# Two graph attention layers: four buffers for the split edge weights, adjacency loaded for each phase, residual sums by DMA

**Profiler page.** One profiled execution on the slowest core, in us unless ns is written; L12 is line 12 of the kernel. 1 busy time (PEld: TensorE's weight loads), 2 busy tenths in 40 slices (PEclk: granted clock), 3 DMA queues, 4 the chain that ended last, 5 costly groups with the idle time before them and its releaser, 6 DMA issues.

```text
span 1903.8 us, 38522 instructions
## 1 busy us (share of the span) xinstructions
PE 1818.4 (96%) x13952; PEld 1746.8 (92%) x13952; DVE 1734.2 (91%) x2915; ACT 1249.3 (66%) x2993; POOL 657.0 (35%) x1018
## 2 busy tenths in 40 slices
PE   5899999999999999999999999999999999999997
PEld 3899999989999899998999999999999989999897
DVE  5889989898998989989899998999989899898997
ACT  4657657685666856667576675777657676576754
POOL 1523506244151532506234062441615325162000
PEclk9899999999999999999999999999999999999999
DMA  6642210263112721136211461114601345000101
GB/s 148 74 45 46 24 35 29 40 120 48 37 32 37 138 29 43 37 56 112 23 46 34 64 114 12 48 40 72 110 1 54 49 93 75 18 7 12 45 23 34
DMA packets 58365, 100.12 MB, mean 53 GB/s; under 512 B 3904, under 2 KB 49728, under 8 KB 54080
## 3 DMA queue, kind: packets, MB, share of 16 engines
q0 software_dynamic: 4608, 33.56, 17.9%
q1 hardware_dynamic: 53568, 64.11, 10.7%
HBM read 181.40 MB, written 16.91 MB: 104 GB/s over the span
## 4 chain that ended last, share of the span: by engine, by line
PE 79%; DVE 14%; ACT 3%; issue 3%; DMA 0%; SPq 0%; DVEq 0%; ACTq 0%
PE acc L784 22%; PE acc L786 21%; PE acc L785 21%; PE ps_w L746 11%; DVE g_lo L401 6%; DVE g_full L386 4%; PE ps_h L734 3%; ACT g_hi L648 2%; PE acc L746 1%; PE ps_h L767 1%; DVE expy L490 1%; DVE stat L415 1%; DVE xres L495 1%; ACT wh L637 1%; ACT acc_sb L667 0%
## 5 line engine op out<-in xcount | busy, mean ns | idle before, releaser
L784 PE MATMUL acc<-v_hi,g_hi 128*128 128x258 f32 x4096 | 1206.6, 295 | 54.2 <-DVE g_lo L401 53.4
L786 PE MATMUL acc<-v_hi,g_lo 128*128 128x258 f32 x4096 | 1159.4, 283 | 0.0
L785 PE MATMUL acc<-v_lo,g_hi 128*128 128x258 f32 x4096 | 1157.2, 283 | 0.0
L648 ACT ACTIVATE g_hi<-g_full 128x1024 fp32r<-128x1024 f32 x512 | 542.1, 1059 | 581.9 <-PE acc L786 535.2
L784 PEld LDWEIGHTS acc<-v_hi,g_hi 128*128 128x128 f32 x4096 | 775.0, 189 | 81.4 <-DVE g_lo L401 76.3
L785 PEld LDWEIGHTS acc<-v_lo,g_hi 128*128 128x128 f32 x4096 | 776.6, 190 | 2.2
L786 PEld LDWEIGHTS acc<-v_hi,g_lo 128*128 128x128 f32 x4096 | 774.3, 189 | 0.0
L386 DVE SCALAR_TENSOR_TENSOR g_full<-beta_b,r_col,adj_t 128x512 f32<-128x512 f32 x1024 | 738.6, 743 | 7.7 <-DVE alone L466 0.3
L401 DVE TENSOR_TENSOR g_lo<-g_full,g_hi 128x1024 fp32r<-128x1024 f32 x512 | 624.5, 1220 | 114.5 <-ACT g_hi L648 99.7
L344 POOL TENSOR_TENSOR vareps<-moment,eps 128x1 f32<-128x1 f32 (+1 forms) x244 | 123.5, 506 | 769.1 <-DVE moment L421 766.6
L746 PE MATMUL ps_w<-wcat,hcol 128*128 128x258 f32 x960 | 248.3, 381 | 0.0
(11 more groups left out here) (60 smaller groups left out, 1084.9 us busy)
## 6 DMA issues: line engine op xcount, KB each, us to landing
adj_t<-in_adj POOLq DMA_DIRECT2D x32, 1024.0 KB, 13.2
xres<-in_x SPq DMA_DIRECT2D x32, 512.0 KB, 11.0
out_x<-xres SPq DMA_DIRECT2D x32, 512.0 KB, 5.3
beta_b<-beta_rows SPq DMA_DIRECT2D x16, 768.0 KB, 4.2
x_in<-in_x SPq DMA_DIRECT2D x96, 128.0 KB, 2.0
beta_b<-beta_rows SPq DMA_DIRECT2D x16, 256.0 KB, 3.6
wcat<-in_L_gnn_W SPq DMA_DIRECT2D x2, 256.0 KB, 6.9
g_full<-in_L_gnn_a SPq DMA_DIRECT2D x2, 256.0 KB, 7.8
```

The source lines that it names most:

```text
L648: nc.scalar.activation(g_hi[:, s % GS, :, :], g_full[:, s % GS, :, :], ACT.Copy).then_inc(g_hi_made, 1)
L784: nc.tensor.matmul(acc[t][:, 0:FW], hi, v_hi[:, kt, :], start=(kt == 0), stop=False)
L785: nc.tensor.matmul(acc[t][:, 0:FW], hi, v_lo[:, kt, :], start=False, stop=False)
L786: ins = nc.tensor.matmul(acc[t][:, 0:FW], lo, v_hi[:, kt, :], start=False, stop=(kt == T - 1))
```

**Old kernel.**

- median of 3 runs: 1905.93 us
- the profiled execution: 1905.82 us
- its span: 1903.8 us
- TensorE matmul busy: 1818.4 us (96%)
- VectorE busy: 1734.2 us (91%)
- ScalarE busy: 1249.3 us (66%)
- GpSimd busy: 657.0 us (35%)
- an adjacency load, 1024 KB, issue to landing: 13.2 us (32 of them)
- mean DMA rate: 53 GB/s

**Computes.**

```python
# layer 0
h = jnp.maximum(_layernorm(x, axis=-1), 0.0)
Wh = h @ W0;  f1, f2 = Wh @ a1, Wh @ a2
e = leaky_relu(f1[:, :, None] + f2[:, None, :], 0.2)
e = jnp.where(adj == 0, -1e9, e)
x = x + softmax(e, axis=-1) @ Wh
# layer 1: the same with its own weights, masked with -9e15, and ELU on the result
x = x + elu(softmax(e, axis=-1) @ Wh)
```

**Patch.**

- `g_hi` and `g_lo` get four buffers (`GS = 4`); `g_full` keeps two (`GF = 2`). The room comes from the adjacency, which is held for one phase instead of two graphs: it is loaded for every phase (64 loads of 1 MB instead of 32), each chunk when that chunk's place is free.
- ScalarE's rounding copy of a step stands ahead of the four copies of the accumulators. Two of the four PSUM accumulators get a second bank, used in odd chunks, and the last pair of tiles takes the accumulators in the order 2, 3, 0, 1.
- The residual is added by a DMA with an accumulating write, from `expy` (now four tiles) to `xres`, issued by GpSimd. In layer 0, ScalarE writes the scaled result to `expy`; in layer 1, VectorE forms min(exp, 1) - 1 for two tiles at a time, then max(acc * rden, that) for each tile. The copy of the mean into rows without neighbours stays as it was.
- The maximum over nodes is taken with a diagonal matrix and one multiplication by ones in place of a transpose, a reduction and a spread.
- The projection of the next phase is one step later; its inputs have eight buffers instead of four, its normalised rows three instead of two.

```diff
-    XS = 4
-    GS = 2
+    XS = 8
+    GF = 2
+    HS = 3
+    GS = 4
     LAG = 7
+    LAST = (2, 3, 0, 1)
+    ADJ_OWN = {4: 2, 10: 3}
+    ADJ_NEXT = {15: 0, 20: 1}
...
-        adj_t = sb("adj_t", [P, 2, NC, T, CH], U8)
+        adj_t = sb("adj_t", [P, NC, T, CH], U8)
...
+        acc_odd = [pb(f"acc_odd{t}", [P, 512]) for t in range(2)]
+        def bank(c, t):
+            return acc_odd[t] if t < 2 and c % 2 else acc[t]
...
+            def chunk_add(ph, c):
+                if ph.layer == 0:
+                    pool.wait_ge(z_made, 16 * ph.graph + 4 * c + 4)
+                    wait(pool, res_loaded[c], 16 * ph.graph)
+                else:
+                    pool.wait_ge(elu_made, 16 * ph.graph + 4 * c + 4)
+                pool.dma_start(xres[:, ph.parity, TC * c:TC * c + TC, :], expy[:, :, :],
+                               accum_op=ALU.add).then_inc((out_added if ph.layer else x1_added)[c], 16)
...
+                    late, at = before(ph, s // NQ)
+                    if late is not None and s % NQ == (7 if late.layer else 5):
+                        chunk_add(late, at)
+                    if s in ADJ_OWN:
+                        wait(pool, g_made, COLS * ph.p + 2 * s)
+                        adj_load(ph.graph, ADJ_OWN[s])
+                    if ph.next is not None and s in ADJ_NEXT:
+                        pool.wait_ge(g_made, COLS * ph.p + 2 * s)
+                        adj_load(ph.next.graph, ADJ_NEXT[s])
...
-                if q in (4, 5) and ph.layer == 0:
...
-                        nc.vector.scalar_tensor_tensor(out=row, in0=acc_sb[:, t, 0:F], scalar=rden[:, t:t + 1],
-                                                       in1=row, op0=ALU.mult, op1=ALU.add).then_inc(x1_made, 1)
-                if q in (5, 7) and ph.layer == 1:
...
+                if q in (5, 6) and ph.layer == 1:
+                    lot = (2 * q - 10, 2 * q - 9)
+                    dve.wait_ge(exp_made, j + lot[1] + 1)
+                    both = expy[:, lot[0]:lot[0] + 2, :]
+                    nc.vector.tensor_scalar(both, both, 1.0, -1.0, ALU.min, ALU.add).then_inc(low_made, 2)
+                    dve.wait_ge(low_made, j + lot[1] + 1)
                     for t in lot:
...
+                        nc.vector.scalar_tensor_tensor(
+                            out=expy[:, t, :], in0=acc_sb[:, t, 0:F], scalar=rden[:, t:t + 1], in1=expy[:, t, :],
+                            op0=ALU.mult, op1=ALU.max).then_inc(elu_made, 1)
...
+            def chunk_scale(ph, c, q):
                 j = 16 * ph.graph + 4 * c
...
+                late, at = before(ph, c)
+                act.wait_ge(rden_made, NC * ph.p + c + 1)
+                if q == 3 and late is not None:
+                    act.wait_ge((out_added if late.layer else x1_added)[at], 16 * (late.graph + 1))
+                for t in (2 * q - 6, 2 * q - 5):
+                    if ph.layer == 0:
+                        nc.scalar.activation(expy[:, t, :], acc_sb[:, t, 0:F], ACT.Copy,
+                                             scale=rden[:, t:t + 1]).then_inc(z_made, 1)
+                    else:
+                        nc.scalar.activation(expy[:, t, :], acc_sb[:, t, 0:F], ACT.Exp,
+                                             scale=rden[:, t:t + 1]).then_inc(exp_made, 1)
...
             def phase(ph):
                 for s in range(STEPS):
                     c, q = s // NQ, s % NQ
                     late, at = before(ph, c)
+                    edge_high_ahead(ph, s)
                     if q == 0 and late is not None:
                         acc_keep(late, at)
-                    edge_high_ahead(ph, s)
```

More of the change, by code:

```diff
@@ L56, in gat_kernel @@
     FV = F + 1
-    XS = 4
-    GS = 2
+    XS = 8
+    GF = 2
+    HS = 3
+    GS = 4
     LAG = 7
+    LAST = (2, 3, 0, 1)
+    ADJ_OWN = {4: 2, 10: 3}
+    ADJ_NEXT = {15: 0, 20: 1}
     TILE_AT = {1 + (6 * t) // 5: t for t in range(T)}
     REDUCE_AT = max(TILE_AT) + 4
-    FACTOR_AT = REDUCE_AT + 1
-    EXP_AT = FACTOR_AT + 2
+    LEVEL_AT = REDUCE_AT + 2
+    EXP_AT = LEVEL_AT + 1
     SPREAD_AT = EXP_AT + 1
@@ L97, in gat_kernel @@
         beta_b = sb("beta_b", [P, N])
-        g_full = sb("g_full", [P, GS, 2, CH])
+        g_full = sb("g_full", [P, GF, 2, CH])
         g_hi = sb("g_hi", [P, GS, 2, CH], F32R)
@@ L105, in gat_kernel @@
         wh_mean = sb("wh_mean", [P, 2, FV])
+        alone = sb("alone", [P, TC], U8)
         acc_sb = sb("acc_sb", [P, TC, FW])
-        expy = sb("expy", [P, 2, F])
+        expy = sb("expy", [P, TC, F])
         beta_r = sb("beta_r", [T, P])
@@ L120, in gat_kernel @@
         fmax = sb("fmax", [P, 1])
-        fmax_top = sb("fmax_top", [1, 1])
+        diag = sb("diag", [P, P])
         fmax_all = sb("fmax_all", [P, 1])
@@ L158, in gat_kernel @@
         reduced = sem("reduced")
-        fmax_turned = sem("fmax_turned")
-        top_made = sem("top_made")
-        top_spread = sem("top_spread")
+        fmax_spread = sem("fmax_spread")
         fmax_made = sem("fmax_made")
@@ L170, in gat_kernel @@
         mean_kept = sem("mean_kept")
+        fix_steps = sem("fix_steps")
         beta_stored = sem("beta_stored")
@@ L182, in gat_kernel @@
         acc_kept = sem("acc_kept")
[L183 to L187, removed]
+        rden_made = sem("rden_made")
+        z_made = sem("z_made")
+        exp_made = sem("exp_made")
+        low_made = sem("low_made")
+        elu_made = sem("elu_made")
+        x1_added = [sem(f"x1_added{c}") for c in range(NC)]
+        out_added = [sem(f"out_added{c}") for c in range(NC)]
         block = ctx.enter_context(nc.Block())
@@ L261, in store @@
             def store(graph, parity, c):
-                sp.wait_ge(out_made, 16 * graph + 4 * c + 4)
+                sp.wait_ge(out_added[c], 16 * (graph + 1))
                 sp.dma_start(out_rows[graph, :, TC * c:TC * c + TC, :],
@@ L325, in _, with adj_load @@
         def _(pool):
-            def adj_load(graph, parity, c):
-                pool.dma_start(adj_t[:, parity, c, :, :], adj[graph, c, :, :, :]).then_inc(adj_loaded[c], 16)
+            def adj_load(graph, c):
+                pool.dma_start(adj_t[:, c, :, :], adj[graph, c, :, :, :]).then_inc(adj_loaded[c], 16)
             nc.gpsimd.memset(ones[:], 1.0)
@@ L366, in _ @@
                 if t == 0:
-                    adj_load(0, 0, 0)
+                    adj_load(0, 0)
             pool.wait_ge(beta_in_012, 16)
-            for c in range(1, NC):
-                adj_load(0, 0, c)
+            adj_load(0, 1)
             program(pool, phase)
+            chunk_add(closing()[1], NC - 1)
         @block.vector
@@ L379, in edge_weights @@
                 if kt == 0:
-                    dve.wait_ge(adj_loaded[c], 16 * (ph.graph + 1))
+                    dve.wait_ge(adj_loaded[c], 16 * (ph.p + 1))
                     dve.wait_ge(beta_in_012 if c < NC - 1 else beta_in_3, 16 * (ph.p + 1))
@@ L383, in edge_weights @@
                 if i == 0:
-                    wait(dve, g_lo_made, STEPS * ph.p + NQ * c + m - GS + 1)
+                    wait(dve, g_lo_made, STEPS * ph.p + NQ * c + m - GF + 1)
                 nc.vector.scalar_tensor_tensor(
-                    out=g_full[:, m % GS, i, :], in0=beta_b[:, CH * c:CH * c + CH],
-                    scalar=r_col[:, ph.odd, kt:kt + 1], in1=adj_t[:, ph.parity, c, kt, :], op0=ALU.max, op1=ALU.mult).then_inc(g_made, 1)
+                    out=g_full[:, m % GF, i, :], in0=beta_b[:, CH * c:CH * c + CH],
+                    scalar=r_col[:, ph.odd, kt:kt + 1], in1=adj_t[:, c, kt, :], op0=ALU.max, op1=ALU.mult).then_inc(g_made, 1)
             def edge_weights_ahead(ph, s, i):
@@ L409, in rows_ready @@
                 else:
-                    dve.wait_ge(x1_made, 16 * ph.graph + t + 1)
+                    dve.wait_ge(x1_added[t // TC], 16 * (ph.graph + 1))
                 wait(dve, rstd_steps, 4 * (16 * ph.p + t - 7))
@@ L426, in reduce @@
                 nc.vector.tensor_reduce(out=fmax[:], in_=wh[:, :, F + 1], axis=AX, op=ALU.max).then_inc(reduced, 1)
-            def top(n):
-                dve.wait_ge(fmax_turned, n + 1)
-                nc.vector.tensor_reduce(out=fmax_top[:], in_=ps_w[0:1, 0:P], axis=AX, op=ALU.max).then_inc(top_made, 1)
+                dve.wait_ge(reduced, 3 * n + 2)
+                nc.vector.tensor_scalar(diag[:], ident_f[:], fmax[:], None, ALU.mult).then_inc(reduced, 1)
             def arguments(n):
-                dve.wait_ge(top_spread, n + 1)
-                nc.vector.tensor_copy(fmax_all[:], ps_w[:, P:P + 1]).then_inc(fmax_made, 1)
+                dve.wait_ge(fmax_spread, n + 1)
+                nc.vector.tensor_reduce(out=fmax_all[:], in_=ps_w[:, 0:P], axis=AX, op=ALU.max).then_inc(fmax_made, 1)
                 dve.wait_ge(fmax_made, n + 1)
@@ L447, in values_rest @@
                                         ALU.subtract).then_inc(v_lo_made, 1)
-            def end_shift(ph, c):
-                return 2 if ph.layer == 0 and c == NC - 1 else 0
```

(87 more changed lines are left out.)

28 lines of the change are left out of this document (5 added, 23 removed).

**Predicted.** The prediction took TensorE, busy for 96% of the span, to bound the kernel: 1905.9 - 37 (waits) - 10 (restarts) + 6 (tail), some 1865 us, lowered to 1863 for the shorter opening; range 1845 to 1890 us.

**After the run.** Run time went up by 0.85%.

The changed kernel takes 1921.82 us (median; 1920.12 to 1923.19) against 1905.68 us for the kernel before on the same chip: ratio 1.0085, 95% interval 1.0071 to 1.0099. It is slower by 16 us where 1863 us had been forecast.

The account below looks back on a forecast made before the run.

Parts of the forecast that it names:

- lies off the path except at the end: Added work, 64 summing transfers of 512 KB and doubled adjacency loads, costs nothing except about 6 us at the end.
- VectorE's average rate: VectorE, lighter by some 55 us, stays ahead of TensorE on average, so TensorE rarely waits for low halves.
- all but 8 of the 44.8 us: TensorE's steady-part waits for the low halves of the edge weights, 44.8 us, go but for about 8: minus 37.
- matmul restarts: On TensorE, restarts after the 82 steady-part waits for low halves vanish with those waits, saving some 10 us.
- the tail: At the kernel's end, the last summing transfer must land before the last store starts, adding about 6 us.
- the loop: With two buffers ScalarE waits 535.2 us for TensorE and VectorE 99.7 us for ScalarE; four buffers loosen this by two steps.
- the relief of VectorE: VectorE sheds the layer-0 residual and both ELU passes, gains passes of about 35 and 60 us: lighter by some 55 us.
- the strongest danger: Slow summing transfers sharing the adjacency's queue stop ScalarE at step 3, 2 us per chunk: some 1980 us; slower 0.11.
- The opening: At the kernel's start, a shorter opening moved the forecast from some 1865 us to 1863 us.

**Why the prediction was wrong.**

**The main cause.** The change moved the projection of the next phase's tiles one step later and left in its place the reduction (sums and maximum over all nodes, once in a phase, on VectorE) that needs the last of them. VectorE then stands before it for 62.4 us in all, 4.65 us in each layer-0 phase and 3.41 us in each layer-1 phase, where it had stood 1.4 us, in the opening alone. The lead, the time from the end of a low half to TensorE's first matmul on it, had grown to 3.85 us in the layer-0 phases with four buffers, and falls to 0.05 us, just ahead of the stretch (the last eight steps of a phase and the first four of the next) where VectorE has more work than TensorE: from step 24 of one phase into step 4 of the next VectorE was busy for 43.30 of 43.70 us, while TensorE stood for 4.4 us. With the projection put back alone, the kernel took 1867.3 us instead of 1921.8. With the projection put back and the reduction moved up behind it, so that only the wait returned, it took 1898.1 us. With the delay alone added to the old kernel, that one went from 1904.6 to 1926.6 us.

**The step that failed.** The prediction put the moved projection at nothing: its sum has no term for it, and of the added things it said that what is added "lies off the path except at the end". It checked the new transfers for this and not the moved step. That step cost 54.5 us in the changed kernel. The old trace could have shown it. In its layer-0 phases the copy of the last projected tile ended 0.90 us ahead of the reduction (483.46 + 0.37 to 484.73), in its layer-1 phases 2.25 us, while a step of TensorE with a projection took about 3.7 us there (step 21). These rows are of phase 3:

```profile
483.46 0.37 ACT L610 ACTIVATE wh<-ps_w 128x258 f32<-128x258 f32 x1
484.73 0.18 DVE L425 TENSOR_REDUCE htot<-hsum 128x2 f32<-128x32 f32 x1
```

A VectorE that runs further ahead uses up this slack. With the projection put back and two buffers the copy was still 0.90 us early in the layer-0 phases; with the projection put back and four buffers VectorE waits 1.2 us there in each of them. The deeper ring and the delay thus add up.

**A second step, and some luck.** The prediction argued that VectorE's average rate would stay ahead of TensorE's, and so struck all but 8 of the 44.8 us that TensorE had waited for the low halves after the opening. With the projection put back, 26.8 us of them were left, 22.5 us of that in the first four steps of the phases that prepare a next one, where the lead is used up, whatever the average. Its total for a kernel without the delay is close all the same (1863 us forecast, 1867.3 measured), but not by its terms: the waits for the low halves fell by 17.5 us (53.4 to 35.9) and not by 37, TensorE's busy time by 22.9 us (1818.4 to 1795.5), where 10 us of matmul restarts had been put in without a row for them, and the tail grew by 2.9 us and not by 6. No run shows how much of the 22.9 us was restarts. That the sum still meets the time is partly luck. What it had seen rightly is the loop: ScalarE's wait for TensorE fell from 535.2 to 15.8 us. That the relief of VectorE would pay by itself is not shown: with two buffers, the projection put back and all else changed, the kernel took 1923.4 us, 18.5 more than the old one.

**What it took for the strongest danger did not come.** The summing transfers, in one queue with twice the adjacency loads, were feared to stop ScalarE. They land in 5.4 us (median), and no wait of ScalarE or VectorE for them is in the trace. (Its price of 2 us in each of 64 chunks is 128 us, which on 1863 gives 1991 us and not 1980.)

**VectorE's relief was sized nearly right.** Forecast some 55 us, measured 47.4 us (1734.2 to 1686.8). By the groups it would be more: 151.0 us of passes go, and the two new ones take 26.4 and 56.4 us where 35 and 60 had been estimated, so 68.2 us. But the records of neighbouring instructions overlap by about 0.1 us (`htot` ends at 604.25 + 0.19 = 604.44 us, and the reduction behind it starts at 604.35), and adding groups counts that twice. All of VectorE's records added one by one went down by 72.9 us (1931.8 to 1858.9), the time in which two of them overlap by 25.6 us (197.7 to 172.1), which leaves the 47.4 us but for rounding; the engine's own busy time is the one to go by.

**The tail was sized too large.** From the start of the last matmul to the end: 11.4 us before and 14.3 after, so 2.9 us more, not 6. The timelines of the ends, of the old kernel and then of the changed one:

```profile
1899.60 0.75 DVE L495 SCALAR_TENSOR_TENSOR xres<-expy,xres 128x256 f32<-128x256 f32 x2
1900.38 0.37 SPq L263 DMA_DIRECT2D out_x<-xres  x1
```

```profile
1909.24 0.88 DVE L495 SCALAR_TENSOR_TENSOR expy<-acc_sb,rden,expy 128x256 f32<-128x256 f32 x2
1910.42 0.86 POOL L367 DMA_DIRECT2D xres<-expy  x1 [9.80 <-DVE expy L495]
1914.92 0.37 SPq L267 DMA_DIRECT2D out_x<-xres  x1
```

From VectorE's end to the store's issue it is 0.03 us before (1899.60 + 0.75 to 1900.38) and 4.80 us after (1909.24 + 0.88 to 1914.92), so the transfer adds 4.8 us; the shorter chain of the ELU ahead of it gives some 1.9 us back.

**Where the 14.5 us of span lie.** The opening is 1.7 us shorter (2 had been allowed for it), the tail 2.9 us longer, and the part between the first and the last pair 13.3 us longer. In it, the closing phase, the only one that prepares no next phase and so has no reduction, went from 102.7 to 100.3 us. The middle layer-1 phases went from 116.2 to 117.4 us, the layer-0 phases stayed at 115.6 us, and seven stretches of half clock add some 8 us.

**What is still left of the wait that was to go.** With the projection put back, TensorE still waits 35.9 us for the low halves, 9.2 us of it in one wait at the start. In the layer-1 phases the lead sinks from 2.17 us at step 29 to 0.05 at step 31 and stays there into step 3 of the next phase, where ELU, the remainders of the values, statistics and the predicated copy meet on VectorE. No kernel was run that moves these.

**What to carry to other kernels.**

What a deeper ring has built up lasts only until the next rendezvous, a place where the engine that runs ahead must wait for the slow one: here the lead of 3.85 us was gone at one such place in each phase. Find every such place, however rare, where it waits for something made in step with the slow engine, and see that its input is ready earlier by the whole new lead. When a producer is moved by a step in a schedule with fixed slots, move its consumers too, and then check what they in turn must be early for; moved to one step later here, the reduction let the row vector of the next phase land too late. Do not judge by averages where stretches differ: VectorE was busy for 88% of the span and for 43.30 of 43.70 us behind that place. A wait of 4 us in 115 is nothing in a share of busy time and decided this case; look for new rows in the list of waits, and set them beside the lead at that step.

**What the runs showed of the hardware.**

The granted clock fell to half for single stretches of 3.4 us in the midst of dense matmuls after one pause of TensorE of 1.7 to 1.8 us, and not after every one. Three kernels had a pause of 1.71 to 1.77 us in each of 14 phases: the changed kernel with 7 half-clock stretches in the steady part, the same with two buffers with 6, and the one with the later reduction with 3. The five kernels whose pauses in the steady part were 1.61 us at the longest had none. Each stretch began 0.2 to 1.5 us after TensorE had started again and cost about 1.1 us of its phase. The pause is at step 3, and it is 0.23 us longer where the projection is late (1.76 us, and 1.53 us with it put back; 1.53 and 1.30 us in the old kernel with and without the delay); by the code, TensorE then has no tile to turn in step 2. What else decides whether a pause is followed by a half-clock stretch is open.

A DMA that adds 512 KB from SBUF into SBUF landed in 5.4 us (median), as fast as a plain load of that size (5.3 us), beside 1 MB adjacency loads in its own queue.

The records of neighbouring VectorE instructions overlap: 197.7 us in all in the old kernel, 172.1 us in the changed one, which has 192 instructions fewer.

In the changed kernel 44.2 us of VectorE's idle time before the low halves, and 53.1 us with the projection put back, have no releaser that the profile shows. The second kernel has more of it and is faster, so it does not explain the difference; what it is stays open.
